# Layer 0's attention done by halves of the queries, with the maxima folded in by transposing DMAs

### What does this kernel compute?

```python
mod = silu(c) @ ada_w + ada_b                     # shift, scale, gate, twice
h = modulate(layer_norm(x, ln1_w, ln1_b), sh_msa, sc_msa)
q, k, v = h @ wq, h @ wk, h @ wv                  # 16 heads x 9
att = softmax(einsum('bhqd,bhkd->bhqk', q, k) / sqrt(9))
x = x + g_msa * (einsum('bhqk,bhkd->bhqd', att, v) @ wo + wo_b)
h = modulate(layer_norm(x, ln2_w, ln2_b), sh_mlp, sc_mlp)
x = x + g_mlp * (gelu(h @ fc1_w + fc1_b) @ fc2_w + fc2_b)
# layer 1: the same attention (own tokens as queries), then experts:
# x = x + g_mlp * sum_e cw[e] * (gelu(h @ w1[e] + b1[e]) @ w2[e] + b2[e])
```

### What was edited?

The 512 queries of layer 0's attention are treated in two halves of 256, all 16 heads for the first half and then all for the second. There are 32 slots; slot k is a half, a pair of heads and 128 queries.

- The two heads of a pair are two 64-row tiles of TensorE, in place of keys padded with zeros over 128 rows. A slot issues both heads' scores of 512 keys into two banks, and VectorE takes both negated maxima in one reduction of 128x2x512.
- GpSimd writes the two parts of the negated maxima into the tokens' copy of the queries; a transposing DMA issued by SyncE brings them into `qmT0`, in place of TensorE's transposes and VectorE's copy from PSUM. They are queued behind the loads of the weights on the same queue, in which the loads are also in another order.
- The scores for the exponentials lag 6 slots behind those for the maxima. The exponentials stay 64 of 128x512, through three banks.
- Each pair's keys and queries leave PSUM in one copy of 128x1024 in place of three of 512 columns.
- GpSimd's work on the weights is cut into single operations, of which one follows each slot's maxima; what is left of it goes behind, some of it into layer 1.
- The first half's output heads, projection, residual, norm and first feed-forward matmuls are issued among the last slots; its gelus, the second half's last products with the values and its chain follow in a new hand-written order. Layer 1's projections for the first half are issued before the second half's feed-forward ends.
- The silu at the start is ScalarE's own function; column products of the modulation are spread out. Layer 1 and the routing keep their shape.

The diff, cut to its core:

```diff
-MAX0_OPS = 2 * T
-EXP_LAG = 6
...
+NSLOT = U * NPAIR * TU
+LAG = 6
+NGRP = U * NHG
+NQM = 3
+NPROB = 3
+KQ_SLOT = {2: 2, 3: 3, 6: 4, 7: 5, 9: 6, 10: 7}
+PV_SLOT = {11: (0, 0), 12: (0, 2), 15: (1, 0), 16: (1, 2), 19: (2, 0), 20: (2, 2), 23: (3, 0), 24: (3, 2), 29: (4, 0), 30: (4, 2)}
+OT_SLOT = {13: 0, 17: 1, 21: 2, 25: 3, 31: 4}
+OS_AFTER = {6: 0, 10: 1, 14: 2, 18: 3, 24: 4}
+HEADS_SLOT, PROJ_SLOT = 27, 28
+COPY_SLOT, RES_SLOT = 26, 27
+COL_SLOT = 20
 PV1_AT = ((4, 4, 5, 5), (6, 6, 7, 7), (9, 9, 9, 9))
 OUT1_AT = (5, 7, 9, 10)
...
+            for k in range(NSLOT):
+                u, n, j = slot_of(k)
+                hg, pp, _ = pair_of(n)
+                g = k // TU
+                sp.wait_ge(a0["part"], 2 * (k + 1))
+                if g >= NQM:
+                    sp.wait_ge(a0["st"], 4 * (g - NQM + 1))
+                sp.dma_start_transpose(qmT0[:, g % NQM, j * P:(j + 1) * P],
+                                       qk[:, 0, hg, TU * u + j, 2 * pp:2 * pp + 2, :].rearrange("p h c -> p (h c)")).then_inc(qm_in[g % NQM][j], 16)
...
+            def max_parts(k):
+                u, n, j = slot_of(k)
+                hg, pp, _ = pair_of(n)
+                qm = qk[:, 0, hg, TU * u + j, 2 * pp:2 * pp + 2, :]
+                pool.wait_ge(a0["m_max"], k + 1)
+                pool.tensor_copy(qm[:, :, MXC], nmx[:, k, :]).then_inc(a0["part"], 1)
+                pool.wait_ge(a0["part"], 2 * k + 1)
+                pool.tensor_tensor(qm[:, :, MXC + 1], nmx[:, k, :], qm[:, :, MXC], ALU.subtract).then_inc(a0["part"], 1)
...
+            split_begin(*g3)
+            max_parts(5)
+            split_middle(*g3)
+            max_parts(6)
+            split_end(*g3)
+            pool.wait_ge(a0["spp"], 3 * NSPLIT)
+            for k in range(7, NSLOT):
+                max_parts(k)
+                if k >= 8:
...
-                    for n in range(NPAIR + 2):
-                        for m in range(MAX0_OPS):
-                            at = MAX0_OPS * (n - 1) + m - EXP_LAG
-                            if 0 <= at < MAX0_OPS * NPAIR:
-                                e, i = divmod(at, MAX0_OPS)
-                                hg, pp, u = pair_of(e)
-                                if i == 0 and e >= 4:
-                                    act.wait_ge(q["pv"], hg - 1)
-                                act.wait_ge(q["st"], at + 1)
-                                act.activation(prob0[:, u, 2 * pp + i % 2, i // 2, :], ps[:, at % NSC0, :],
-                                               ACT.Exp, scale=1.0 / 3.0).then_inc(q["ex"], 1)
...
+            def kq_out0(n):
+                act.wait_ge(a0["kq_tr"], n + 1)
+                act.activation(kqT[:, n, :, :].rearrange("p k c -> p (k c)"), psb[KQ0_BANK[n]], ACT.Copy).then_inc(a0["kq_ev"], 1)
+            for n in range(1, 4):
+                kq_out0(n)
+            for e in range(NSLOT):
+                u, n, cp = slot_of(e)
+                g = e // 4
+                if LAG + e in KQ_SLOT:
+                    kq_out0(KQ_SLOT[LAG + e])
+                if e % 4 == 0 and g >= NPROB:
+                    act.wait_ge(a0["pv"], g - NPROB + 1)
+                for hh in range(2):
+                    v = 2 * e + hh
+                    act.wait_ge(a0["st"], v + 1)
+                    act.activation(prob0[:, g % NPROB, 2 * (n % 2) + hh, 2 * cp:2 * cp + 2, :].rearrange("p c q -> p (c q)"),
+                                   ps[:, EX_BANK + v % NEX, :], ACT.Exp, scale=1.0 / 3.0).then_inc(a0["ex"], 1)
+                if e in OS_AFTER:
+                    o = OS_AFTER[e]
+                    act.wait_ge(a0["pv"], o + 1)
+                    if o >= 2:
+                        act.wait_ge(a0["ot"], o - 1)
...
+            gelu_out(0)
+            modulate(1, 1)
+            modulate(2, 0)
+            gelu_out(1)
+            preload(ACT.Exp, 4)
+            for t in range(TU):
...
-                        split_keys(v, q["spv"], 1 + NSPLIT * NHV[l] + NSPLIT_K * hg, hg, range(TU, T), sp_v[:, hg])
-                if l == 0:
-                    for n in range(NPAIR + 1):
-                        parts = max_parts(q, n - 1, T) if is_pair(n - 1) else ()
-                        for m in range(MAX0_OPS):
-                            if is_pair(n):
-                                at = MAX0_OPS * n + m
-                                v.wait_ge(q["mx_mm"], at + 1)
-                                v.reduce_max(mx[:, n % 3, m // 2, m % 2:m % 2 + 1], ps[:, MAX_BANK + at % NMAX0, :], AX.X).then_inc(q["mx"], 1)
-                            if m < len(parts):
-                                parts[m]()
-                            if n < NPAIR and m == OU_AT and (n, 1) in TOKENS_AT:
-                                outputs(0, TOKENS_AT.index((n, 1)))
-                            if parts and m == QM_EV_AT:
-                                v.wait_ge(q["qm_tr"], n)
-                                v.tensor_copy(qmT[:, (n - 1) % 2, :], psb[TR_BANK][:, 0:S]).then_inc(q["qm_ev"], 1)
...
+            for k in range(NSLOT):
+                v.wait_ge(a0["m_mm"], k + 1)
+                b = 2 * (k % 2)
+                v.tensor_reduce(nmx[:, k, :], ps[:, b:b + 2, :], AX.X, ALU.max, negate=True).then_inc(a0["m_max"], 1)
+                if k in OT_SLOT and OT_SLOT[k] < 4:
+                    outputs0(OT_SLOT[k])
+                if COL_SLOT <= k < COL_SLOT + NMOD:
+                    v.wait_ge(s["ada1_in"], 16)
+                    column(NMOD + k - COL_SLOT)
+                if k == COL_SLOT + NMOD:
+                    modulation(1)
+                if k == COPY_SLOT:
+                    heads_out(0, 2)
+                    last_heads_out(0, 2)
+                if k == RES_SLOT:
+                    residual_proj(0)
+            stats(1, 0)
+            outputs0(4)
+            normalise(1, 0)
+            normalise_parts(1, 0)
+            outputs_copied(5)
+            modulate_main(1, 0)
+            modulated_parts(1, 0)
+            outputs0(5)
+            tail_parts(1, 0)
+            outputs_copied(6)
+            outputs0(6)
+            columns(2)
+            modulation(2)
+            heads_out(1, 3)
+            outputs_copied(7)
+            outputs0(7)
+            last_heads_out(1, 4)
+            residual_ffn(0)
+            tile_sums(2, 0)
+            residual_proj(1)
+            stats(1, 1)
+            residual_ffn(1)
+            tile_sums(2, 1)
+            variances(2, 0)
+            normalise(1, 1)
+            normalise_parts(1, 1)
+            normalise(2, 0)
+            modulated_parts(1, 1)
+            tail_parts(1, 1)
+            tails(2, 0)
+            columns(3)
+            modulation(3)
+            residual_ffn(2)
+            tile_sums(2, 2)
+            tile_variance(2, 2)
+            residual_ffn(3)
+            tile_sums(2, 3)
+            tile_variance(2, 3)
+            variance_eps(2, 1)
+            normalise(2, 1)
+            tails(2, 1)
...
+            def max_scores(k):
+                u, n, j = slot_of(k)
+                if k == 0:
+                    pe.wait_ge(a0["k0_ev"], 1)
+                elif n and u == 0 and j == 0:
+                    pe.wait_ge(a0["kq_ev"], n)
+                if k == 1:
+                    pe.wait_ge(s["gates_a"], 2)
+                if k >= 2:
+                    pe.wait_ge(a0["m_max"], k - 1)
+                q0 = (TU * u + j) * P
+                for hh in range(2):
+                    r = slice(PW * hh, PW * (hh + 1))
+                    last = mm(ps[:, 2 * (k % 2) + hh, :], kqT[r, n, 1, q0:q0 + P], kqT[r, n, 0, :], start=True, stop=True,
+                              tile_position=(PW * hh, 0))
+                last.then_inc(a0["m_mm"], 1)
+            def exp_scores(e):
+                u, n, cp = slot_of(e)
+                g = e // TU
+                if cp == 0:
+                    for j in range(TU):
+                        pe.wait_ge(qm_in[g % NQM][j], 16 * (g // NQM + 1))
+                if e == 0:
+                    pe.wait_ge(a0["kq_ev"], 3)
+                if 2 * e + 1 >= NEX:
+                    pe.wait_ge(a0["ex"], 2 * e + 1 - NEX + 1)
+                for c in range(2):
+                    for hh in range(2):
+                        r = slice(PW * hh, PW * (hh + 1))
+                        k0 = (2 * cp + c) * P
+                        last = mm(ps[:, EX_BANK + (2 * e + hh) % NEX, c * SU:(c + 1) * SU], kqT[r, n, 0, k0:k0 + P], qmT0[r, g % NQM, :],
+                                  start=True, stop=True, tile_position=(PW * hh, 0), skip_group_check=True)
+                        if c:
+                            last.then_inc(a0["st"], 1)
+            def head_outputs0(g, cs):
+                hg = g % NHG
+                if cs[0] == 0:
+                    if g == 0:
+                        pe.wait_ge(a0["kq_ev"], NPAIR - 1)
                     else:
-                        pe.wait_ge(q["spv"], U * NSPLIT * (hg + 1) if l == 0 else 1 + NSPLIT * NHV[l] + NSPLIT_K * (hg + 1))
```

(188 more changed lines are left out.)

1296 lines of the change are left out of this document (587 added, 709 removed), and 3 rows, old and new, of the table PV_AT.

### What does the profiler show before the change?

The page is one execution under the profiler, slowest core; times in us unless marked ns, Lnnn a source line. Parts: engine busy times, 40 slices in busy tenths (PEclk is TensorE's granted clock), DMA queues, the critical chain, the costliest instruction groups (busy, mean ns, idle before and its releaser), DMA issues.

```text
span 168.8 us, 3896 instructions; the slowest of 8 cores (166.0 to 168.8 us)
## 1 busy us (share of the span) xinstructions
PE 144.1 (85%) x1056; PEld 78.1 (46%) x1070; DVE 113.6 (67%) x353; ACT 86.9 (51%) x172; POOL 71.2 (42%) x139
## 2 busy tenths in 40 slices
PE   6738959969999989999989999899878789788994
PEld 2224733433423344333324645587444445444983
DVE  0497782599997896889762279636687999325551
ACT  3001513435998797976787501434239795741330
POOL 3157699887777777798001211001166000001200
PEclk9978985599999999999999999999999999999999
DMA  3896697510000000000025000000000000000000
GB/s 59 240 238 176 150 222 167 157 48 0 2 2 4 0 0 6 0 0 4 2 46 240 0 0 4 0 0 0 6 0 0 0 0 8 0 4 0 0 4 17
DMA packets 5691, 7.61 MB, mean 45 GB/s; under 512 B 295, under 2 KB 4682, under 8 KB 5441
## 3 DMA queue, kind: packets, MB, share of 16 engines
q1 hardware_dynamic: 5527, 7.30, 16.4%
q10 hardware_dynamic: 144, 0.07, 0.3%
HBM read 7.29 MB, written 0.07 MB: 44 GB/s over the span
## 4 chain that ended last, share of the span: by engine, by line
PE 61%; DVE 13%; issue 13%; ACT 6%; DMA 3%; POOL 1%; DVEq 1%; ACTq 0%; POOLq 0%
PE ps L996 11%; PE ps L986 7%; PE ps L990 7%; PE ps L974 4%; DMA X<-in_x 3%; PE ps L1299 3%; PE ps L1123 3%; PE ps L1270 3%; PE ps L880 2%; PE ps L917 2%; PE ps L910 2%; PE ps L1208 2%; DVE mx L726 2%; PE ps L981 2%; PE ps L1144 2%
## 5 line engine op out<-in xcount | busy, mean ns | idle before, releaser
L726 DVE TENSOR_REDUCE mx<-ps 128x1 f32<-128x512 f32 x64 | 41.7, 683 | 10.9 <-PE ps L986 6.8
L491 ACT ACTIVATE arena<-ps 128x512 f32<-128x512 f32 x64 | 35.8, 605 | 12.7 <-PE ps L990 12.4
L292 POOL TENSOR_TENSOR rstd<-ve,minus_half 128x2 f32<-128x2 f32 (+1 forms) x7 | 4.8, 680 | 53.3 <-DVE ve L561 53.3
L990 PE MATMUL ps<-qmT,kT 128*128 128x512 bf16 x62 | 23.2, 379 | 1.7 <-ACT arena L491 0.8
L996 PE MATMUL ps<-arena,vS 128*32 128x256 f32 (+1 forms) x384 | 23.8, 351 | 0.6 <-ACT arena L510 0.3
L986 PE MATMUL ps<-kT,qT 128*128 128x512 bf16 x57 | 22.5, 408 | 1.4 <-DVE mx L726 1.0
L880 PE MATMUL ps<-warm 128*128 128x512 bf16 x62 | 19.4, 450 | 1.7 <-DVE warm L640 1.6
L417 ACT ACTIVATE hT<-ps,ab_b,ab_a 128x256 f32<-128x256 f32 (+1 forms) x7 | 3.8, 549 | 22.5 <-PE ps L889 11.4
L996 PEld LDWEIGHTS ps<-arena,vS 128*32 128x32 f32 x384 | 9.0, 108 | 11.4 <-issue 10.1
L986 PEld LDWEIGHTS ps<-kT,qT 128*128 128x128 bf16 x64 | 6.3, 101 | 16.2 <-issue 15.1
L464 ACT ACTIVATE kT<-ps 64x512 bf16<-64x512 bf16 x16 | 9.4, 590 | 6.8 <-PE ps L974 6.6
(11 more groups left out here) (173 smaller groups left out, 266.6 us busy)
## 6 DMA issues: line engine op xcount, KB each, us to landing
w<-in_w SPq DMA_DIRECT2D x1, 1296.0 KB, 15.6
w_m<-in_w SPq DMA_DIRECT2D x1, 1152.0 KB, 5.3
w_rest<-in_w_parts SPq DMA_DIRECT2D x1, 919.6 KB
w_m<-in_ada_cols SPq DMA_DIRECT2D x1, 870.0 KB, 9.1
wq_m<-in_wqkv SPq DMA_DIRECT2D x1, 432.0 KB, 7.2
arena<-in_ada_cols SPq DMA_DIRECT2D x1, 290.0 KB, 6.3
X<-in_x SPq DMA_DIRECT2D x2, 144.0 KB, 5.7
arena<-in_ada_gates SPq DMA_DIRECT2D x1, 288.0 KB
```

The source lines that it names most:

```text
L491: act.activation(prob0[:, u, 2 * pp + i % 2, i // 2, :], ps[:, at % NSC0, :], ACT.Exp, scale=1.0 / 3.0).then_inc(q["ex"], 1)
L726: v.reduce_max(mx[:, n % 3, m // 2, m % 2:m % 2 + 1], ps[:, MAX_BANK + at % NMAX0, :], AX.X).then_inc(q["mx"], 1)
L990: return mm(to, kT[:, 2 * n + hh, j * P:(j + 1) * P], qmT[:, n % 2, 0:w], start=True, stop=True)
```

### How fast was the old version?

| what | value |
|---|---|
| time, median of 3 runs | 171.34 us |
| span of the profiled execution, slowest core | 168.8 us |
| TensorE, busy share of each 10 us from 30 to 90 us | 0.80, 0.94, 0.97, 0.90, 0.97, 0.91 |
| VectorE, the same stretches | 0.81, 1.00, 0.79, 0.77, 0.94, 0.64 |
| ScalarE, the same stretches | 0.39, 0.99, 0.78, 0.87, 0.73, 0.79 |
| granted TensorE clock, the same stretches | 0.77, then 1.00 |
| busy over the span: TensorE, VectorE, ScalarE, GpSimd | 144.1, 113.6, 86.9, 71.2 us |
| chain of waits, by engine | TensorE 61%, VectorE 13%, issue 13%, ScalarE 6%, DMA 3% |

### Did it help?

The kernel now needs 6.6% more time.

The changed kernel takes 183.1 us (median of 4 runs, 181.1 to 183.88) where the kernel before takes 171.23 us (median of 4 runs, 170.58 to 171.39): a ratio of 1.0664, with a 95% interval of 1.0586 to 1.0742. The change makes the kernel slower by 12 us, and the forecast was 161.3 us.

The account below looks back on a forecast made before the run. ScalarE, with 45 us of work in layer 0's attention, was to become the limit. The sum was 171.3 - 5 (earlier last exponential) - 6 (stage behind it) + 1 (layer 1) = 161.3 us, between 154 and 171.

Parts of the forecast that it names:

- layer 1 loses about 1 us by GpSimd's deferred weights: In layer 1, GpSimd's work on the weights moved there from layer 0 was to cost about 1 us.
- From the last exponential to the end of layer 1's projections 25 us in place of 31: Behind layer 0's attention, half of the chain done or with matmuls ready was to save 6 us, despite the serial second half.
- The last exponential ends 5 us earlier: In layer 0's attention, exponentials were to start at 38 us and end at about 88, with 5 us of stalls.
- the joined reduction: In layer 0's attention, one VectorE reduction of 1024 columns was to cost 1.22 us, 32 of them 39 us.
- the wide copies: In layer 0's attention, ScalarE was to make four copies of twice the width at 1.05 us.
- The strongest way to be slower: In layer 0, 32 transposing DMAs passing singly at 2.2 us take 70 us; last exponential near 108, kernel about 180 us.

### Why was the prediction wrong?

The main cause of the measured outcome: in layer 1's attention a VectorE write of two numbers per partition is held for 8.48 us, and TensorE waits for it. It is held from GpSimd's last split of weights (into bf16 parts) to the end of the 11 products of weights with a gate that follow it without a gap; the change moved both there from beside layer 0's attention. One wait on GpSimd ahead of those products brings the kernel from 183.1 to 176.3 us; the same 8 splits and 11 products put into layer 1 of the kernel before bring it from 171 to 181.1 us. The step that failed is the term "layer 1 loses about 1 us by GpSimd's deferred weights": layer 1 lost 10.1 us (55.0 against 44.9, means of 8 cores). I had priced the work by its amount, and not looked at how GpSimd's and VectorE's instructions meet.

- *GpSimd's deferred work costs 1 us.* For the products alone this came out: moved into layer 1 of the kernel before they left the time at a ratio of 1.0002 and made layer 1 1.0 us longer. With the splits in front of them the step missed the seam, the point at which the last split runs into the first product without a gap. And without the stall, with the one wait there, layer 1 was still 2.2 us longer than before (47.2 against 44.9).
- *From the last exponential to the end of layer 1's projections 25 us in place of 31.* It took 33.7 us. The new order has two waits of the second half's norm without matmuls in them; TensorE was busy for 1.27 and 1.55 us of 5 there (with only gaps added between the products), and behind them the granted clock fell to half, 1.2 GHz in place of 2.4: 0.70 of full speed in the mean of 5 us behind the first, 0.50 behind the second. The ten feed-forward matmuls took 3.8 to 4.2 us (2.5 with the clock kept up), the eight of the last projection 4.2 us in place of 2.2. With matmuls on constant data in those waits, on top of gaps between GpSimd's products, this stage took 30.4 us and the kernel 173.3 in place of 176.2. So 3.3 us of my miss is the clock. The rest of the 6 us that I expected to gain isn't there even at full clock: 30.4 against 31.0. I had written that the second half's chain stays serial and alternates with the first half's work on VectorE and TensorE; that this is why the gain stayed away is argued and not shown, as no run took it away.
- *The last exponential ends 5 us earlier.* The parts were right: the joined reduction takes 1.219 us (estimated 1.22), the wide copies 1.03 us, the transposing DMAs are no limit (2.2 us from issue to landing, 32 within 49 us), and on one core the exponentials ran from 38.05 to 88.27 us, as forecast. On the others they ended at up to 92.67 us. And I compared with the slowest core of before, whose exponentials ended at 92.85 us; the mean of its 8 cores was 91.5, and of the changed kernel's 90.0. The term was 1.5 us and not 5. Of the 50 us on that one core, the last 13 of the 32 slots (a slot is a pair of heads and 128 queries) took 1.70 us each, against 1.38 in the middle: there ScalarE waits for TensorE, up to 2.08 us at a time (3.0 us on two other cores). Ahead of the longest of these waits TensorE itself stood 1.75 us for a VectorE write that came behind the first half's norm.
- *The strongest way to be slower.* I named the transposing DMAs, should they pass one at a time at 2.2 us. They land 2.2 us after issue, but 32 of them were issued within 49 us and the profile shows no wait for them, and the way that came true wasn't among those I had weighed.

The sum in place of mine, in us: 171.2, -1.5 for the earlier last exponential, +2.7 behind it, +10.1 for layer 1, makes 182.5 against 183.1 measured. With gaps between the products and matmuls in TensorE's waits 2 us of loss were left (ratio 1.0118). Its stages, means of 8 cores: first exponential 1.1 us later than before, exponentials 2.1 us shorter, the stage behind them 0.6 us shorter, layer 1 3.6 us longer (48.6 against 44.9). So what is left lies in layer 1, beside GpSimd's splits and products, where VectorE's small writes still took up to 0.99 us; what share each has wasn't separated.

### What carries over to other kernels?

When work is moved on an engine that "has time", look at what runs beside it at the new place, and in what order: GpSimd's 11 products cost nothing in layer 1 of the kernel before (ratio 1.0002), and with 8 splits running into them there 10 us, most of it through a single small write of VectorE. Beside such a chain of short VectorE writes try a wait in GpSimd's row where one kind of work runs into another; here one was worth 6.8 us, and ten gaps between the products instead of it gave the same (176.3 and 176.2 us). And an order that opens new waits for TensorE needs its fillers again: matmuls on constant data in two waits gave back 2.9 us.

### What did the runs show of the hardware?

A VectorE write can be held far longer than the GpSimd instruction that runs beside it. In two kernels it was pending 0.2 and 0.6 us before the seam (the point where one GpSimd operation ends and the next starts) from a split (102 partitions, bf16 out) to a product (128 partitions, float32), with no gap there. It got in neither at that seam nor at any of the 10 between the products, and took 8.48 and 8.86 us; with a gap of 0.20 us at the seam it took 0.24 us. Writes that came up within the row of products got in at the next seam without a gap, after 0.45 to 0.74 us. A form with one input in SBUF (8.47 us) was held as long as the one with two. VectorE's reductions from PSUM ran beside the same row at their usual 0.68 us.

The Trainium skill, in "SBUF — State Buffer", section "Who interferes with whom", says that VectorE and GpSimd share a pair of SBUF ports, that a VectorE instruction contends for it in a two-port mode or with two inputs in SBUF, and that whichever issues first holds it for the whole instruction while the other fully blocks. The waits of up to 0.74 us, about one product, agree with that. The wait of 8.48 us spans 11 instructions of GpSimd, and there the measurement goes further than one instruction's hold. Why a write that has missed the first seam misses the others too is open: the runs show when it happens and that a gap ends or prevents it, not what in the chip decides it. Whether the kind of the last split or only its timing matters wasn't tried.
